# Attention output with tokens on partitions, sums as a 17th column of V, and a new order of the work behind P times V

## What was changed

O comes out with tokens on partitions: P is the stationary operand, and V, with a column of ones behind each head's 16, the moving one, so that a head's sum is its 17th column. VectorE inverts 16 sums per token and normalises; two transposes on TensorE bring O back to channels on partitions, and VectorE copies it to `o_t`. On TensorE the scores of the tile two on and O's transposition now stand behind P times V, ahead of `mlp_up`; on VectorE `o_copy` and the masked scores come ahead of `gate_up`. In the first group the order is changed likewise.

```diff
@@ -114,10 +114,9 @@
         m_t = sb("m_t", [P, 2, P], F32R)
         s_sb = sb("s_sb", [P, 2, HEADS * SEQ])
         mask_add = sb("mask_add", [P, NT, SEQ])
-        v_diag = sb("v_diag", [P, TILES, PAIRS, BT, 2, D])
-        head_ones = sb("head_ones", [P, 2, D])
-        ones_m = sb("ones_m", [P, 4, D])
-        sum_inv = sb("sum_inv", [P, CK * P])
+        v_diag = sb("v_diag", [P, TILES, PAIRS, BT, 2, D + 1])
+        o_nat = sb("o_nat", [P, HEADS * D])
+        sum_inv = sb("sum_inv", [P, HEADS])
         o_t = sb("o_t", [P, CK, P])
 
         gate = sb("gate", [P, 2, GTOK])
...
@@ -146,13 +145,15 @@
         w1 = [w[:, W1_AT:W2_AT].rearrange("p (k n) -> p k n", k=CK) for w in (w_hi, w_lo)]
         w2 = [w[:, W2_AT:W_COLS].rearrange("p (j n) -> p j n", j=FJ) for w in (w_hi, w_lo)]
         h1, h2, g_t = (h1_hi, h1_lo), (h2_hi, h2_lo), (g_hi, g_lo)
-        first_o = ps_c[:, :, 0:P].rearrange("p b (c q) -> p b c q", c=CK)
-        first_sum = ps_c[:, :, P:2 * P].rearrange("p b (c q) -> p b c q", c=CK)
-        ps_o = ps_c[:, 0, 0:CK * P].rearrange("p (c q) -> p c q", c=CK)
-        ps_sum = ps_c[:, 1, 0:CK * P].rearrange("p (c q) -> p c q", c=CK)
-        ps_proj = ps_c[:, 0, 2 * P:2 * P + C]
+        first_o = [ps_c[b * SEQ:(b + 1) * SEQ, b, 0:HEADS * (D + 1)].rearrange("p (h d) -> p h d", h=HEADS) for b in range(BT)]
+        ps_o = ps_c[:, 0, 0:HEADS * (D + 1)].rearrange("p (h d) -> p h d", h=HEADS)
+        ps_ot = ps_c[:, 1, 0:C].rearrange("p (c q) -> p c q", c=CK)
+        ps_proj = ps_c[:, 1, C:2 * C]
+        first_ot = [bank[:, C:2 * C].rearrange("p (c q) -> p c q", c=CK)
+                    for bank in (ps_m[:, 1], ps_m[:, 1], ps_a[:, 2], ps_a[:, 3])]
+        o_heads = lambda ap: ap.rearrange("p (h d) -> p h d", h=HEADS)
         first_proj = [ps_m[:, 1, 0:C], ps_m[:, 1, 0:C], ps_a[:, 2, 0:C], ps_a[:, 3, 0:C]]
-        max_at = lambda n: ps_c[:, 1, 2 * P:3 * P] if n < 2 else ps_m[:, 0, 0:P]
+        max_at = lambda n: ps_c[:, 1, 3 * P:4 * P] if n < 2 else ps_m[:, 0, 0:P]
         ps_spt = ps_a[:].rearrange("p r (a w k) -> p (r a) w k", a=4, w=2)
         PARTS = ((0, 0), (0, 1), (1, 0))
 
...
@@ -474,25 +475,37 @@
                 if n == 0:
                     pe.wait_ge(maxt_copied, 2)
                     pe.wait_ge(v_copied, TILES)
+                    pe.wait_ge(v_ones, 1)
                 else:
-                    pe.wait_ge(o_done, n)
-                for hp in range(2):
+                    pe.wait_ge(o_normed, BT * n)
+                for c in range(CK):
                     for r in range(ROWS):
-                        for b in range(BT):
-                            seq = slice(b * SEQ, (b + 1) * SEQ)
-                            pe.matmul(ps_c[row_tile(r), b, P:2 * P],
-                                      ones_m[seq, 2 * hp:2 * hp + 2, :].rearrange("p h d -> p (h d)"),
-                                      first_p[seq, n % 2, r, :, hp, :], start=(hp == 0), stop=(hp == 1))
-                for c in range(CK):
-                    for hp in range(2):
-                        for r in range(ROWS):
+                        for hp in range(2):
                             for b in range(BT):
                                 seq = slice(b * SEQ, (b + 1) * SEQ)
-                                last = pe.matmul(ps_c[row_tile(r), b, c * SEQ:(c + 1) * SEQ],
-                                                 v_m[seq, t, c * ROWS + r, 2 * hp:2 * hp + 2, :]
-                                                 .rearrange("p h d -> p (h d)"),
-                                                 first_p[seq, n % 2, r, c, hp, :], start=(hp == 0), stop=(hp == 1))
+                                j = c * ROWS + r
+                                last = pe.matmul(first_o[b][:, 2 * j + hp, :], first_p[seq, n % 2, r, c, hp, :],
+                                                 v_m[seq, t, j, 3 * hp, :], start=True, stop=True)
                 last.then_inc(pv_done, 1)
+
+            def first_o_transposed(n):
+                pe.wait_ge(o_normed, BT * n + BT)
+                if n == 0:
+                    pe.wait_ge(h1_scaled, 2 * CK)
+                if n == 1:
+                    pe.wait_ge(x1_done, 1)
+                for c in range(CK):
+                    last = pe.transpose(first_ot[n][:, c, :], o_nat[:, c * P:(c + 1) * P], ident[:])
+                last.then_inc(ot_done, 1)
+
+            def o_transposed(g, t):
+                n = TILES * g + t
+                pe.wait_ge(o_normed, BT * TILES + n - TILES + 1)
+                if t > 0:
+                    pe.wait_ge(x1_done, n)
+                for c in range(CK):
+                    last = pe.transpose(ps_ot[:, c, :], o_nat[:, c * P:(c + 1) * P], ident[:])
+                last.then_inc(ot_done, 1)
 
             def scores(g, t):
 
@@ -534,24 +547,19 @@
                 n = TILES * g + t
                 a = n - TILES
                 if t > 0:
-                    pe.wait_ge(sum_inverted, n)
+                    pe.wait_ge(o_normed, BT * TILES + a)
                 else:
                     pe.wait_ge(vdiag_built, 2 * TILES * g)
+                    pe.wait_ge(v_ones, 3)
                 for r in range(ROWS):
                     pe.wait_ge((pt_first, pt_second)[r // 2], a + 1)
                     for c in range(CK):
-                        last = pe.matmul(ps_sum[row_tile(r), c, :], head_ones[:].rearrange("p h d -> p (h d)"),
-                                         p_t[:, r // 2, 2 * (r % 2) + c, :], start=True, stop=True)
-                last.then_inc(sum_done, 1)
-                if t > 0:
-                    pe.wait_ge(x1_done, n)
-                for c in range(CK):
-                    for b in range(BT):
-                        at = slice(b * SEQ, (b + 1) * SEQ)
-                        for r in range(ROWS):
-                            last = pe.matmul(ps_o[row_tile(r), c, at],
-                                             v_diag[:, t, c * ROWS + r, b].rearrange("p h d -> p (h d)"),
-                                             p_t[:, r // 2, 2 * (r % 2) + c, at], start=True, stop=True)
+                        j = c * ROWS + r
+                        for b in range(BT):
+                            at = slice(b * SEQ, (b + 1) * SEQ)
+                            last = pe.matmul(ps_o[at, 2 * j:2 * j + 2, :].rearrange("p h d -> p (h d)"),
+                                             p_t[:, r // 2, 2 * (r % 2) + c, at],
+                                             v_diag[:, t, j, b].rearrange("p h d -> p (h d)"), start=True, stop=True)
                 last.then_inc(pv_done, 1)
 
             def projection(g, t):
@@ -659,15 +667,19 @@
                     if b < FJ:
                         mlp_gate(m, b)
                     p_times_v(g, t)
+                    if t + 2 < TILES:
+                        scores(g, t + 2)
+                        o_transposed(g, t)
                     if b < FJ:
                         mlp_up(m, b)
-                    if t + 2 < TILES:
-                        scores(g, t + 2)
+                    if t == 2:
+                        o_transposed(g, t)
                     if t == 2:
                         mlp_gate(m, b + 1)
                     if more and t == 3:
                         x_transposed(g + 1)
                     if t == 3:
+                        o_transposed(g, t)
                         if m == 0:
                             wait_w_lo(pe, W_CHUNKS - 2)
                             wait_w_lo(pe, W_CHUNKS - 1)
@@ -691,18 +703,22 @@
                 first_p_times_v(0)
                 scores_t(2)
                 first_scores(3)
+                first_o_transposed(0)
                 first_p_times_v(1)
                 projection(0, 0)
                 max_transposed(3)
                 scores_t(3)
+                first_o_transposed(1)
                 first_p_times_v(2)
                 projection(0, 1)
                 k_proj(1, (0,))
                 first_p_times_v(3)
+                first_o_transposed(2)
+                q_proj(1, (0,))
                 projection(0, 2)
-                q_proj(1, (0,))
+                first_o_transposed(3)
+                k_proj(1, (1,))
                 projection(0, 3)
-                k_proj(1, (1,))
                 q_proj(1, (1,))
                 x1_transposed(0)
                 v_proj(1, (0, 1))
...
@@ -1163,10 +1179,8 @@
 
         @block.vector
         def _(dve):
-            dve.memset(v_m[:], 0.0).then_inc(zeroed, 1)
-            dve.memset(m_hl[:].bitcast(F32), 0.0).then_inc(zeroed, 1)
-            dve.memset(ones_m[:], 0.0).then_inc(zeroed, 1)
-            dve.memset(head_ones[:], 0.0).then_inc(zeroed, 1)
...
@@ -1317,6 +1326,13 @@
 
             def h2_second(g):
                 adaln_second(g, h2_hi, h2_hi_done, h2_lo, h2_lo_done)
+
+            def v_diag_ones():
+
+                dve.wait_ge(vdiag_zeroed, TILES)
+                for hp in range(2):
```

(66 more changed lines are left out.)

## The computation

```python
def _attention(x, attention_mask, qkv_w, proj_w, proj_b):
    ...
    attn = jnp.einsum('bhnd,bhmd->bhnm', q, k) * HEAD_DIM ** (-0.5)
    attn = jnp.where(mask == 0, -jnp.inf, attn)
    all_inf = jnp.all(attn == -jnp.inf, axis=-1, keepdims=True)
    attn = jnp.where(all_inf, 0.0, attn)
    p = jax.nn.softmax(attn, axis=-1)
    out = jnp.einsum('bhnm,bhmd->bhnd', p, v).transpose(0, 2, 1, 3).reshape(B, N, C)
    return out @ proj_w.T + proj_b
...
x = x + _attention(_adaln(x, c, ...), attention_mask, qkv_w, proj_w, proj_b)
x = x + _mlp(_adaln(x, c, ...), mlp_w1, mlp_b1, mlp_w2, mlp_b2)   # silu(x1) * x2 @ w2.T
```

## The kernel as it stood

| | before |
|---|---|
| time, median of 3 | 263.85 us (262.81 to 268.7) |
| the profiled execution: time, span | 264.57 us, 262.8 us |
| granted TensorE clock, share of full | 0.994 |
| PE busy | 256.2 us (97%), 2980 records |
| PEld (weight loads) busy | 217.3 us (83%) |
| DVE / ACT / POOL busy | 186.6 (71%) / 155.0 (59%) / 98.4 us (37%) |
| chain that ended last, by engine | PE 90%, DVE 4%, ACT 3%, issue 1%, POOL 1% |
| DVE reciprocal of the sums, L1383 | x12, 21.1 us, mean 1758 ns |

### One profiled run, no edit

The page is one execution under the profiler, slowest core; times in us unless marked ns, Lnnn a source line. Parts: engine busy times, 40 slices in busy tenths (PEclk is TensorE's granted clock), DMA queues, the critical chain, the costliest instruction groups (busy, mean ns, idle before and its releaser), DMA issues.

```text
span 262.8 us, 7071 instructions
## 1 busy us (share of the span) xinstructions
PE 256.2 (97%) x2980; PEld 217.3 (83%) x2980; DVE 186.6 (71%) x295; ACT 155.0 (59%) x314; POOL 98.4 (37%) x95
## 2 busy tenths in 40 slices
PE   7999899999999999999999999999999999999996
PEld 7979787887787879897878889897878889988895
DVE  5765877499889867546989786546988776266653
ACT  5637584658679673654588774654586753155440
POOL 1384376607565534124077415024065521130000
PEclk9979999999999999999999999999999999999999
DMA  6953200000200000003000001000000000100002
GB/s 224 364 146 120 84 4 5 2 2 0 82 2 1 2 0 17 28 22 100 2 2 0 2 0 39 4 22 21 4 2 0 2 0 22 60 0 2 0 0 80
DMA packets 6798, 9.69 MB, mean 37 GB/s; under 512 B 1008, under 2 KB 5360, under 8 KB 6768
## 3 DMA queue, kind: packets, MB, share of 16 engines
q1 hardware_dynamic: 6480, 8.70, 10.1%
q10 hardware_dynamic: 288, 0.56, 0.6%
HBM read 7.15 MB, written 2.10 MB: 35 GB/s over the span
## 4 chain that ended last, share of the span: by engine, by line
PE 90%; DVE 4%; ACT 3%; issue 1%; POOL 1%; DVEq 0%; POOLq 0%; ACTq 0%
PE ps_m L316 31%; PE ps_m L619 13%; PE ps_a L316 10%; PE ps_c L316 5%; PE ps_c L566 4%; PE ps_a L529 4%; PE ps_a L511 3%; PE ps_c L543 3%; PE ps_a L619 2%; PE ps_c L619 2%; PE ps_c L324 2%; PE ps_c L552 2%; PE ps_a L431 1%; PE ps_a L373 1%; PE ps_c L491 1%
## 5 line engine op out<-in xcount | busy, mean ns | idle before, releaser
L316 PE MATMUL ps_m<-h_hi,w_hi 128*128 128x512 f32 x116 | 49.7, 428 | 0.0
L316 PE MATMUL ps_m<-h_lo,w_hi 128*128 128x512 f32 x116 | 45.6, 393 | 0.0
L316 PE MATMUL ps_m<-h_hi,w_lo 128*128 128x512 f32 x116 | 45.5, 392 | 0.0
L930 ACT ACTIVATE g_hi<-gate 128x512 fp32r<-128x512 f32 x32 | 20.3, 636 | 36.5 <-DVE gate L1425 36.5
L1058 POOL TENSOR_TENSOR s_sb<-s_sb,s_max 128x1024 f32<-128x1024 f32 x12 | 23.5, 1955 | 28.8 <-DVE s_max L1376 28.8
L1417 DVE SCALAR_TENSOR_TENSOR gate<-ps_m,vec,gate 128x512 f32<-128x512 f32 x28 | 20.9, 747 | 13.0 <-PE ps_m L316 11.7
L1080 POOL TENSOR_TENSOR g_lo<-gate,g_hi 128x512 fp32r<-128x512 f32 x11 | 14.2, 1295 | 39.8 <-ACT g_hi L930 39.8
L619 PE MATMUL ps_m<-w_hi,g_hi 128*128 128x256 f32 x96 | 27.8, 289 | 0.0
L619 PE MATMUL ps_m<-w_lo,g_hi 128*128 128x256 f32 x96 | 27.0, 281 | 0.0
L619 PE MATMUL ps_m<-w_hi,g_lo 128*128 128x256 f32 x96 | 27.0, 281 | 0.0
L316 PEld LDWEIGHTS ps_m<-h_hi,w_hi 128*128 128x128 f32 x116 | 21.8, 188 | 5.7 <-issue 0.6
(11 more groups left out here) (188 smaller groups left out, 622.9 us busy)
## 6 DMA issues: line engine op xcount, KB each, us to landing
out<-y SPq DMA_DIRECT2D x16, 128.0 KB, 1.7
x_in<-x SPq DMA_DIRECT2D x3, 512.0 KB, 3.9
gate<-weights SPq DMA_DIRECT2D x2, 512.0 KB, 6.0
y<-weights SPq DMA_DIRECT2D x2, 512.0 KB, 5.2
w_raw<-weights SPq DMA_DIRECT2D x2, 512.0 KB, 3.8
w_raw<-weights SPq DMA_DIRECT2D x3, 256.0 KB, 5.5
x<-x SPq DMA_DIRECT2D x1, 512.0 KB, 4.1
s_sb<-mod_w ACTq DMA_DIRECT2D x1, 512.0 KB, 4.9
```

The lines of the kernel that those rows point to most:

```text
L316: last = pe.matmul(dst, lhs[a][:, k, lhs_at], rhs[b][:, k, rhs_at], start=(k == 0 and (a, b) == PARTS[0]), stop=(k == n - 1 and (a, b) == ...
L930: act.activation(g_hi[:, j, :], gate[:, j % 2, :], ACT.Copy).then_inc(g_hi_done, 1)
```

## Forecast, written ahead of the run

The prediction took TensorE (97% busy) as the bound. It summed 0.6 us more in the middle groups and 2 in the first, minus a little of the few waits, to about 1.5 us more: 265.0 us, 80% range 260 to 271.

## Measured

Run time went up by 6.3%.

The changed kernel takes 279.81 us (279.23 to 280.38, four runs), where the kernel before takes 263.85 us; measured side by side the ratio is 1.0626, 95% interval 1.0565 to 1.0687. It is 6% slower. Some executions of these kernels begin slowly (in one, 12 early products of 512 columns took 5.42 us, in the changed kernel's trace 2.94) and end 3 to 8 us later; the ratio leaves them out.

The account below looks back on a forecast made before the run.

Parts of the forecast that it names:

- the first group at 2 us in all: First group: 1.32 us per tile becomes 64 double-width loads, some 0.3 us more each tile, and two transposes: 2 us.
- The 0.3: First group: 64 loads of double width were to cost some 0.3 us more per tile than the 1.32 us before.
- the prediction's own price of 30 to 37 ns for a load: Middle groups' P times V: each 64-column load at 30 to 37 ns, 1.0 to 1.2 us per tile, no gain over 1.04.
- 0.6 us predicted: Middle groups: the net extra time forecast for TensorE, 0.6 us.
- The two transposes: Middle groups: two added per tile at 0.11 us each, 0.22 us, or 2.6 us over 12 tiles.
- The gap of 0.36 us ahead of the scores: Middle groups: one issue gap of 0.36 us should go in two of four tiles, 2.2 us less.
- the wait for VectorE's normalising: Middle groups: transposes wait for VectorE about as long as the scores take, so 0 to 0.3 us for six tiles.
- VectorE's 16.7 us less shows no gain: VectorE: about 1 us per tile less work was to give back nothing, as TensorE hardly waits for it.
- The way that the prediction named for a slower end: P times V: if 64-column halves do not overlap, a tile takes about 1.9 us, total about 275 us; slower by over 2%: 0.21.

## Review

### Why the prediction was wrong

The prediction was 265.0 us, about 1.5 us more than before, with 260 to 271 as its range; 279.81 us was measured.

**The step that failed: the first group at 2 us in all.** For each of the first group's four tiles the prediction replaced sums and P times V, 1.32 us, by 64 loads of double width at 0.3 us more, and two transposes; the clock had no term. The first group took 14.0 us more. The main cause is TensorE's clock: the changed blocks stream 17 columns behind each 64-column load, and right behind the first of them the granted clock fell from 1.00 to 0.50 (2.4 to 1.2 GHz) and stayed there for about 20 us. With those products streaming 68 columns, and loads, order and waits as they were, the clock stayed at 1.00, the group's attention took 8.5 us less, and the kernel 270.7 us at best instead of 279.2. With 17 columns left in tile 0 alone and 68 in the other three the clock fell right behind tile 0's block again, and the group took 2.9 us more than with 68 in all four. So 8.5 of the 15.7 us between the two traces are the clock, shown by an edit that touches no load and no wait. Only 17 and 68 columns were tried there. TensorE was busy through the fall (2.00 of the 2.00 us up to it, then 9.60 of 9.60), so that no share of busy time and no list of waits could give it away; the clock line does. The Trainium skill (TensorE: Matmul & The Clock Gate, Part 1) tells that the lower rate is the default and that activity releases it; the trace agrees in the two levels, 1.00 and 0.50, and shows the fall in a stretch where TensorE's records leave no gap.

The other 5.5 us of the first group came at full clock. With the 68-column products TensorE was busy 22.73 us there, against 18.83 us in the kernel before, 3.9 us more: a block took 2.06 us (1.97 with 17 columns), against 1.32, so 0.7 more and not 0.3, about 3 us for four, and the transposes 0.2 to 0.4 us a tile. The 0.3 did not follow from the prediction's own price of 30 to 37 ns for a load either: 64 of them are 1.9 to 2.4 us, 0.6 to 1.1 more than 1.32. TensorE was also idle longer, 2.32 us against 0.77: 0.85 us for the copy of O ahead of tile 2's projection, and 1.02 instead of 0.23 us ahead of the transposition of x1. These parts are read from the trace and were not tried one by one. The new path from P times V to the projection's operand is no shorter there than the long reciprocal and the multiplication, 1.76 + 0.42 = 2.2 us: two reciprocals 0.54, two multiplications 0.87, the transposes 0.4 and the copy 0.42 are 2.2 us too.

**The middle groups: 0.6 us predicted, 2.4 measured by the traces.** With the first group put back alone the kernel took 267.05 us, 1.0132 (1.0105 to 1.0159) of the kernel before; that is 3.5 us, of which the traces place 2.4 behind the first group. The estimate of the double-width loads was right here: 1.01 us for 32 of them, 31.6 ns each, in the 30 to 37 ns that the prediction gave. The two transposes took 0.22 us where nothing held them up, as priced, and the tiles without a wait became 0.2 to 0.3 us longer. The gap of 0.36 us ahead of the scores did go, as forecast. The mis-sized term is the wait for VectorE's normalising, put at 0 to 0.3 us for six tiles: it is 0.51 us in each of them, 3.1 us in all, more than the 2.2 us that the gaps were to give back. The scores cover 0.45 us of loads; the way over VectorE is 0.26 + 0.42 us and the signals between. So each of these six tiles became 0.30 us longer, 9.62 instead of 9.32 us from one P times V to the next, where the prediction's terms made it shorter. The twelve tiles together cost about 3.3 us; the rest of the traces ran slightly shorter, the MLP at the end 39.5 us instead of 39.8, for which they show no reason.

**What held.** VectorE's 16.7 us less shows no gain, as said: TensorE sets the pace, with 91% of the chain after and 90% before. The way that the prediction named for a slower end, two 64-column halves that do not overlap and 1.9 us per middle tile, did not come about: the block took 1.06 to 1.08 us. The time ended slower by another way than the one named.

### What to carry to other kernels

When a product gets a form with fewer streamed columns per load, price it by its loads and look at the granted clock behind it as well: here the half clock fell on all that followed for 20 us, scores, projections and q, k, v products. In the first group 17 columns between small products cost 8.5 us in this way, and streaming 68 in their place cost 0.09 us a block and kept the clock. In the middle groups 34 columns between products of 512 ran at a clock of 1.00; what makes the difference between the two places was not tried. And where a new step of TensorE depends on another engine, lay the length of that engine's path beside the work put in between: 0.45 us of loads did not cover 0.7 us of VectorE.

### What the runs showed of the hardware

- Widening the moving operand of the first group's P times V from 17 to 68 columns, with a 64-column load per product, made 64 records take 2.06 instead of 1.97 us at full clock. The 64 loads alone take 1.98 of the 2.06 us: they set the pace, and the columns were nearly free.
- In the middle groups the weight loads pause 0.35 us ahead of P times V, where the array goes from 128*128 to 128*64 tiles, but not ahead of the scores, where it goes from 128*64 to 32*64: loads of the scores begin at 91.48 us, right behind the last ones of P times V, which end at 91.44. The Trainium skill (TensorEngine Tiling (Array Packing), Key Properties) says that a change of tiling mode drains the engine; the trace agrees in the first case, and shows no idle time of the loads in the second.
- VectorE gained nothing here from half the partitions: a multiplication on 64 x 256 took 0.42 us, one on 128 x 256 0.42 too; a reciprocal took 0.26 us on 64 x 16 and on 128 x 16. The first group normalises a tile in two halves, 0.54 + 0.87 = 1.41 us, the middle groups in one whole, 0.26 + 0.42 = 0.68.
